# Fewer semaphore waits on VectorE in a recurrent scan step

**Profile.** How to read it: one execution, slowest core, us unless ns; L and a number is a source line. 1 busy time by engine, 2 the same in 40 slices (tenths; PEclk the granted TensorE clock), 3 DMA queues, 4 the chain that set the end, 5 groups by cost and what they waited for, 6 DMA issues and landing times.

```text
span 1293.7 us, 29576 instructions
## 1 busy us (share of the span) xinstructions
PE 986.0 (76%) x7066; PEld 864.9 (67%) x7066; DVE 1212.3 (94%) x6183; ACT 861.3 (67%) x2792; POOL 1006.0 (78%) x2108
## 2 busy tenths in 40 slices
PE   5777778877777777777777777777777777777786
PEld 3666667766666666666666666666666666666786
DVE  4899999999999999999999999999999999999941
ACT  3576666777777777777767777777776777776531
POOL 3788778788888888888888888878888888877732
PEclk9898988999999999999999999999999999998899
DMA  4211111011111101111110111111011111101000
GB/s 147 66 31 30 33 33 21 20 35 33 35 35 35 21 20 35 34 34 36 35 22 18 35 34 34 36 35 23 21 32 34 34 35 33 25 18 28 5 8 7
DMA packets 163135, 41.60 MB, mean 32 GB/s; under 512 B 135312, under 2 KB 152976, under 8 KB 162960
## 3 DMA queue, kind: packets, MB, share of 16 engines
q1 hardware_dynamic: 162688, 39.67, 14.0%
q10 hardware_dynamic: 272, 0.03, 0.0%
HBM read 28.46 MB, written 9.11 MB: 29 GB/s over the span
## 4 chain that ended last, share of the span: by engine, by line
DVE 70%; issue 14%; ACT 7%; PE 5%; SPq 1%; POOL 1%; DMA 1%; ACTq 0%; DVEq 0%; POOLq 0%
DVE S L827 22%; DVE Pk L793 18%; DVE PS L817 9%; ACT PS L585 7%; DVE PS L809 6%; DVE delta L799 5%; DVE cst L852 2%; PE PS L1162 2%; DVE gate_t L867 1%; PE PS L1111 1%; DVE bo L844 1%; DVE shift L860 1%; SPq L318 1%; PE PS L1122 1%; DVE cmv L856 1%
## 5 line engine op out<-in xcount | busy, mean ns | idle before, releaser
L454 POOL TENSOR_TENSOR bS<-S,vb_ring 128x96 f32<-128x96 f32 (+1 forms) x1024 | 417.3, 408 | 215.5 <-DVE S L827 213.6
L580 ACT ACTIVATE G<-S,r_ring 128x96 f32<-128x96 f32 (+1 forms) x1024 | 406.4, 397 | 81.4 <-DVE S L827 34.6
L585 ACT ACTIVATE PS<-PS 128x96 f32<-128x96 f32 (+1 forms) x1024 | 267.8, 262 | 283.1 <-PE PS L1111 142.8
L1111 PE MATMUL PS<-bS,ident 128*128 128x96 f32 x1024 | 239.7, 317 | 246.2 <-DVE PS L809 243.6
L1111 PEld LDWEIGHTS PS<-bS,ident 128*128 128x128 f32 x1024 | 157.1, 193 | 338.2 <-DVE PS L809 336.4
L445 POOL TENSOR_TENSOR Pq<-S,q_ring 128x256 f32<-128x256 f32 x512 | 377.5, 737 | 0.7 <-DVE S L827 0.7
L827 DVE SCALAR_TENSOR_TENSOR S<-PS,r_ring,G 128x96 f32<-128x96 f32 (+1 forms) x1024 | 350.0, 342 | 12.1 <-ACT PS L585 8.8
L1122 PE MATMUL PS<-Pq,ident 128*128 128x128 f32 x2048 | 275.3, 281 | 33.9 <-POOL Pq L445 33.9
L809 DVE TENSOR_TENSOR PS<-delta,PS 128x96 f32<-128x96 f32 (+1 forms) x1024 | 293.5, 287 | 2.9 <-POOL bS L454 0.7
L793 DVE TENSOR_TENSOR Pk<-S,PS 128x96 f32<-128x96 f32 (+1 forms) x1024 | 286.9, 280 | 3.2
L799 DVE TENSOR_REDUCE delta<-Pk 128x3 f32<-128x99 f32 (+1 forms) x1024 | 287.1, 280 | 1.2
(11 more groups left out here) (102 smaller groups left out, 1156.2 us busy)
## 6 DMA issues: line engine op xcount, KB each, us to landing
q_ring<-q_scratch SPq DMA_DIRECT2D x32, 256.0 KB
kn_ring<-kn_scratch SPq DMA_DIRECT2D x32, 256.0 KB, 2.9
vb_scratch<-vb_st SPq DMA_DIRECT2D x32, 128.0 KB, 4.8
vb_ring<-vb_scratch SPq DMA_DIRECT2D x32, 128.0 KB, 2.1
bo_own<-bo SPq DMA_DIRECT2D x256, 8.0 KB, 1.9
x_in<-x_dram SPq DMA_DIRECT2D x32, 64.0 KB
out_dram<-o_st SPq DMA_DIRECT2D x32, 64.0 KB
kn_scratch<-kn_st SPq DMA_DIRECT2D x126, 16.0 KB
```

The lines of the kernel that those rows point to most:

```text
L454: nc.gpsimd.tensor_tensor(bS[:, HALF[h]], S[:, (g - 1) % SR, HALF[h]], vb_ring[:, c % 2, 1, HALF[h], s].unsqueeze(2).to_broadcast([P, ROWS ...
L580: nc.scalar.activation(G[:, HALF[h]], S[:, (g - 1) % SR, HALF[h]], ACT.Copy, scale=r_ring[:, c % 2, 1, s:s + 1]).then_inc(G_ready[h], 1)
L585: nc.scalar.activation(U[h], pre[h], ACT.Tanh).then_inc(U_ready[h], 1)
L1111: nc.tensor.matmul(PS[:, A, 0:ROWS[0] * N], ident[:, :], bS[:, HALF[0]].rearrange("p i j -> p (i j)"), start=False, stop=True, skip_group_ ...
```

**Timings so far.**

- median of 3 runs: 1295.61 us (1294.44 to 1296.4)
- profiled execution, its own time: 1295.5 us
- span of the profiled execution: 1293.7 us
- VectorE (DVE) busy: 1212.3 us, 94%
- GpSimd (POOL) busy: 1006.0 us, 78%
- TensorE (PE) busy: 986.0 us, 76%
- ScalarE (ACT) busy: 861.3 us, 67%
- chain of work that ended last: DVE 70%, issue 14%, ACT 7%, PE 5%

**Task.**

```python
retrieved = einsum('bnij,bnj->bni', S, kn)
delta = v_t - retrieved
outer = delta[..., :, None] * kn[..., None, :]
S_upd = tanh(beta_t[..., None] * S + outer)
S_new = (1.0 - w) * S + w * S_upd        # w: the router's weight of the block
Sq = einsum('bnij,bj->bni', S_new, q_t)
```

**Change tried.** The outer product of half 0 no longer waits for the decayed state on VectorE; TensorE waits for it ahead of the matmul that reads it. Blends keep the wait for the tanh, and lose the one for G and, in half 0, the one for the products with q. ScalarE issues the G of a half ahead of the tanh of the same half and step; GpSimd issues the q product of an earlier step ahead of the decayed state.

```diff
             def outer_product(h, g):
                 c, s = divmod(g, CH)
                 dve.wait_ge(delta_ready[h], g + 1)
-                if h == 0:
-                    dve.wait_ge(bS_ready[0], g + 1)
-                    if g == 0:
-                        dve.wait_ge(bank_opened, 1)
+                if g == 0 and h == 0:
+                    dve.wait_ge(bank_opened, 1)
                 nc.vector.tensor_tensor(outer[h], ...).then_inc(outer_ready[h], 1)
             def blend(h, g):
                 c, s = divmod(g, CH)
                 dve.wait_ge(U_ready[h], g + 1)
-                dve.wait_ge(G_ready[h], g + 1)
-                if h == 0:
-                    dve.wait_ge(q_used, g + 1)
-                    if s == 0:
-                        dve.wait_ge(r_in[c % 2], 16 * (c // 2 + 1))
+                if h == 0 and s == 0:
+                    dve.wait_ge(r_in[c % 2], 16 * (c // 2 + 1))
                 nc.vector.scalar_tensor_tensor(out=S[:, g % SR, HALF[h]], in0=U[h], ...)
         # TensorE
             def add_decayed(g):
+                pe.wait_ge(bS_ready[0], g + 1)
                 pe.wait_ge(outer_ready[0], g + 1)
                 nc.tensor.matmul(PS[:, A, 0:ROWS[0] * N], ident[:, :], bS[:, HALF[0]]...)
```

**Outcome.** The kernel needs nearly the same time, 0.23% less.

With the change the kernel takes 1292.30 us (median of 16 runs, 1290.38 to 1295.42), and before, beside it, 1295.61 us (median of 16, 1292.72 to 1298.42). The ratio is 0.9977, with a 95% interval of 0.9968 to 0.9985: 3.3 us less. The profiled execution took 1291.47 us, with a span of 1289.7 us (before 1295.5 and 1293.7).

A forecast was written before the change was run, and what follows sets the result against it. VectorE's own work was taken to bound the kernel. Of at most 6.2 us of idle that could vanish (2.9 at outer products, 3.3 at blends), about 1.5 was expected: 1295.6 - 1.5, predicted 1294.0 us, range 1289.0 to 1297.5.

The forecast's parts named there:

- The waits that go are met long before, and VectorE's own work is the bound: VectorE's blends and outer products: idle only 12.1 us (8.8 for the tanh) and 2.9 us before them, removed waits nearly all met.
- The wait instructions take no time: VectorE's first-half and second-half blends, with three and two waits: no room seen for a price per wait.
- The reading from two spacings: Blends start 0.22 us after a 160-column reduction and 0.16 us after a 96-column outer product; 64 more columns explain 0.06 us.
- the shorter instruction stream: VectorE's stream, with fewer instructions, may add a little to the gain; no size given.
- The sum: VectorE idle that can vanish: 2.9 us at outer products plus 3.3 at blends, at most 6.2; about 1.5 expected.
- TensorE hides the added wait: On TensorE the new wait is met early, ahead of the one that blocks; 0.1 us of lateness is hidden too.
- the strongest way to slower: Extra wait between outer product and tanh delays the matmul 0.12 us; 512 steps lose 0.02 us each, 1306 us; slower 0.09.
- The way to faster by more: Each wait costs VectorE issue time hidden by the spacing: 0.01 us a step more, 5 us, giving 1290; over 0.2% faster 0.28.

**Why the prediction was right, and where a step missed.**

The main cause of the 3.3 us: three extra wait instructions a step stood in VectorE's stream, and one of them was really held, by the decayed state. At a place that comes every 128 instructions of the stream, an instruction with such a wait ahead of it mostly started 0.14 to 0.28 us late. In 404 steps of the profiled execution, instructions at these places were late 25 times before the change (5.16 us), 18 of them the outer product of half 0 and the blends, which had the extra waits; after it they were late 4 times (0.63 us), and none of the 4 was one of these. Blends of half 1 at such a place were late 22 times of 28 with their wait instruction and never of 10 without it, in the traces of the six kernels of this case. With wait instructions put back at the same places, on semaphores that were met since the start, the kernel took 1296.14 us against 1296.42 before the change; with as many put elsewhere in the stream, 1293.06 us.

*The time.* Forecast were 1294.0 us with 1289.0 to 1297.5, a small gain. Measured are 1292.30 us. "Within 0.2%" was put at 0.63 and "faster by over 0.2%" at 0.28; the ratio of 0.9977, interval 0.9968 to 0.9985, lies just past that line, and the interval straddles it. That the forecast came within 1.7 us of the time is partly luck: half the gain was forecast, and from idle time, which was not its main source.

*The waits that go are met long before, and VectorE's own work is the bound.* Right for the whole of a usual step: the median distance between any two neighbours didn't move, and VectorE stays 94% busy. One part was off: the decayed state was not ready long before. GpSimd finished it 51 ns (median) after VectorE's reduction ahead of the outer product had started. The engine had work then, but its sequencer, whose waits the trace records apart, stood. At the five outer products of half 0 that stood at a 128-instruction place in those steps, the start was 164 to 227 ns late with this wait and 17 to 45 ns with a met wait in its place.

*The wait instructions take no time.* This step failed, and it was the mis-sized term. The reading from two spacings, 0.22 us and 0.16 us, was right for those instructions, and it holds for the median of all. It says nothing of the rare places where the stream goes from one fetched block to the next. The prediction gave "the shorter instruction stream" a little; what went with its wait instructions was the larger part of the gain, and not by the length: a stream of the old length with its waits elsewhere kept the gain (1293.06 us).

*The sum.* It allowed at most 6.2 us of idle time to vanish and expected 1.5. The idle time before the outer products did shrink by 1.5 us (2.9 to 1.4), and that before the blends not at all. The measured 3.3 us couldn't be found in idle time alone: of the 4.0 us between the two spans, VectorE's idle time in all its groups gave 2.4 (81.4 us before, 79.0 after), and the rest was hidden, because a start that is 0.15 to 0.2 us late falls partly into the duration of the neighbour, which otherwise overlaps.

*TensorE hides the added wait.* Right in the end, and wrong in how. I had the new wait, met early, stand ahead of the blocking one. In the trace the first wait written, for the decayed state, is carried by the weight load ahead of the matmul, and the blocking one, for the outer product, became an instruction of its own ahead of it. The matmul then starts 404 ns after the outer product's start instead of 308, and the tanh 873 ns after it instead of 807. From the end of the tanh to its blend 72 ns are left of 137 (medians). Nothing more was lost (with all late starts taken off, the 404 steps took 943.4 us before and 943.9 after), but the strongest way to slower, a delay of 0.12 us against 0.1 us of slack, came near: it was 0.07 us at the tanh. With the waits of the blends gone alone, TensorE as before, the kernel took 0.998 of the time before (1293.49 us), against 0.9977 with the whole change, so a matmul 0.1 us earlier brings nothing that shows; that kernel also keeps the outer product's wait, and the two effects are not told apart.

*The way to faster by more* named a price per wait that the spacing hides, 5 us for a time of 1290. A price there was, of 3.3 us, but as a few dozen large delays and not as 0.01 us in each step.

Two pages bear on this. The Trainium skill's page Perfetto Trace Analysis, section "Per-engine timelines", has an instruction of VectorE sit out its semaphore wait in a queue while the sequencer decodes the next one, and a sequencer-only instruction wait in the sequencer itself. The trace agrees, and shows more: the separate wait at the blend of half 1 is recorded 3 to 6 ns after the outer product ahead of it has started (medians), whether it waits for G or for a semaphore met since the start, so it doesn't get past the instruction that still waits. The Trainium skill's page Runtime: NRT & Kernel Launch, section "Instruction fetch mechanics", has the instruction memory refilled in blocks of 256 instructions and the crossing mostly hidden. The trace agrees for TensorE's stream, with 16 KB a packet (queue q8, 0.92 MB in 56). For VectorE's it doesn't: the late starts repeat every 128 instructions, and queue q14 moved 0.97 MB in 119 packets, 8 KB each; the measurement decides. That the crossing is mostly hidden agrees with 27 of the 52 places of those 404 steps that have no late start before the change, and with 39 of 43 after it.

What stays open. That the places are crossings of fetched blocks is read from their period, from the packets' size and from the packets' starts (within 1.2 us after the place in 49 of 52 blocks); no run changed the fetch itself, and what the sequencer does there for 0.14 to 0.28 us is not shown, nor that it has lost its lead behind a wait instruction, which is my reading of its records. The profiled execution with met waits at the same places had 1.7 us fewer late starts at block places than before the change, while its median was only 0.3 us lower (ratio 0.9996, interval 0.9985 to 1.0007), so the times don't tell how the gain splits between a held sequencer and an instruction more. The late starts give a hint: 5 of the 25, 1.04 us, were outer products of half 0, and these went with a met wait too. A kernel with TensorE's two waits in the other order was not tried.

**What to carry to other kernels.**

Where the busiest engine runs almost without idle time, a wait that is always met can still be worth taking out if it stands just behind an instruction that itself waits, on the path of a recurrence (here 3.3 us of 1296 for three a step); elsewhere in the same stream three a step left the whole gain in place (0.997 of the time before, against 0.9977). Look for such costs not in the sums of idle time but in the distances from start to start, set against their medians, in two traces. And when a wait is moved to another engine, look which of the two became an instruction of its own: here it was the one that blocks, and the sum matmul started 0.1 us later in each step. Writing the one that blocks first should avoid that; no run tried it.

**What the runs showed of the hardware.**

- VectorE's late starts sit at a fixed place in each 128 instructions of its stream, and repeat from run to run: of the places that were 244 to 284 ns late before, the same were 255 to 279 ns late with met waits in their stead.
- Which instruction stands there decides: none of the places at the product of half 0 was late before the change, while the outer product of half 0 was late at every one of its five. The wait instruction ahead decides too: with one on a met semaphore, the outer product of half 1 was late at 4 of 4 places, and without it at none of 19.
- VectorE's instructions came in packets of 8 KB, 128 instructions each, TensorE's in packets of 16 KB, 256 each; a VectorE packet's start follows the place of the late starts by up to 1.2 us.
- The first wait written ahead of an instruction is carried by that instruction, on VectorE and TensorE both; a further one becomes a wait instruction of 21 ns (two semaphores in one: 50 ns) on VectorE and 51 ns on TensorE.
- With the clock granted at 0.62 over a stretch of 1.4 us (a mean of its two levels, 1.2 and 2.4 GHz), after 2.5 us at full clock in which TensorE was busy 1.35 us, two matmuls of 96 columns took 0.71 us instead of 0.43, and the recurrence lost 0.25 us at the next blend.
